# A shift by one row pair in SBUF, issued as two copies of 112 and 15 rows in place of one of 127, in a fused adaLN block with attention and an expert FFN

### What is the reference?

```python
h = _layernorm(x) * (1 + ca) + sa                      # ca, sa, ga ... from silu(c) @ wmod
x = x + ga * attn(h)
h = _layernorm(x) * (1 + cb) + sb
x = x + gb * ffn(h)

def attn(h):
    x = conv1d(h, conv_w, taps=3, padding="SAME") + conv_b     # (2, 1024, 384)
    q, k, v = split(x, 3)                                      # blocks of 128 tokens, W = 128
    qh, kh, vh = q @ wq + bq, k @ wk + bk, v @ wv + bv         # 16 heads of 64
    p = softmax(causal(qh @ kh.T / 8))                         # within a block of 128
    return (p @ vh) @ wo @ proj_w                              # with their biases

def ffn(h):
    base = h @ base_w.T + base_b
    combine = top-2 of softmax(h @ router_w.T), renormalised   # 16 experts
    return base + 0.5 * einsum(combine, h @ A.T, B)            # rank 64
```

### What was edited?

Each shift by one partition is issued as two copies, of the first 112 rows and of the other 15, on the same semaphore, whose count grows from 2 to 3 copies per shift (1 to 2 at a batch's edge). The bytes and the places are the same. SCHEDULE is written anew: the same stages, in another order on the engines.

```diff
     SCHEDULE = """
-        sh:0:0 na:0:0 na:1:0 ht:0:1 ht:0:2 nb:0:0 rp:0:0 sh:0:1 nb:1:0 tz:0:0 sil:0:0 hs:0:1 hs:0:2 ht:0:0 row:0:0
-        ht:0:3 hs:0:0 cols:0:0 hs:0:3 sp:0:0 sp:0:3 tt:0:1 vb:0:0 c:0:12 sp:0:17 sp:0:1 wt:0:0 tt:0:2 sh:1:0 lw:0:0
...
+        ht:0:1 sh:0:0 na:0:0 ht:0:2 rp:0:0 nb:0:0 tz:0:0 na:1:0 ht:0:0 nb:1:0 sil:0:0 hs:0:1 hs:0:2 sh:0:1 row:0:0
+        hs:0:0 wt:0:0 tt:0:1 tt:0:2 tt:0:0 sh:1:0 ht:0:3 cols:0:0 hs:0:3 lw:0:0 xl:2:0 sp:0:0 sp:0:3 vb:0:0 tt:0:3
...
     """
...
-    EARLY = 2
+    EARLY, SPREAD = 2, 112
...
         def shifted_by(j, h):
 
-            return 16 * sum(1 if (first_of(i) if h == 0 else last_of(i)) else 2 for i in range(j % 2, j + 1, 2))
+            return 16 * sum(2 if (first_of(i) if h == 0 else last_of(i)) else 3 for i in range(j % 2, j + 1, 2))
...
                     if n == 0:
                         sp.wait_ge(xn_ready, 2 * j + 2)
-                        sp.dma_start(t_of(j, 0)[1:P], own[0:P - 1]).then_inc(t_shifted[0][j % 2], 16)
+                        sp.dma_start(t_of(j, 0)[1:SPREAD + 1], own[0:SPREAD]).then_inc(t_shifted[0][j % 2], 16)
+                        sp.dma_start(t_of(j, 0)[SPREAD + 1:P], own[SPREAD:P - 1]).then_inc(t_shifted[0][j % 2], 16)
                         if not first_of(j):
                             sp.dma_start(t_of(j, 0)[0:1], before[P - 1:P]).then_inc(t_shifted[0][j % 2], 16)
...
-                        sp.dma_start(t_of(j, 3)[0:P - 1], own[1:P]).then_inc(t_shifted[1][j % 2], 16)
+                        sp.dma_start(t_of(j, 3)[0:SPREAD], own[1:SPREAD + 1]).then_inc(t_shifted[1][j % 2], 16)
+                        sp.dma_start(t_of(j, 3)[SPREAD:P - 1], own[SPREAD + 1:P]).then_inc(t_shifted[1][j % 2], 16)
                         if not last_of(j):
                             sp.dma_start(t_of(j, 3)[P - 1:P], after[0:1]).then_inc(t_shifted[1][j % 2], 16)
```

More of the change, by code:

```diff
@@ L65, in bass_adaln_block @@
     SCHEDULE = """
-        sh:0:0 na:0:0 na:1:0 ht:0:1 ht:0:2 nb:0:0 rp:0:0 sh:0:1 nb:1:0 tz:0:0 sil:0:0 hs:0:1 hs:0:2 ht:0:0 row:0:0
-        ht:0:3 hs:0:0 cols:0:0 hs:0:3 sp:0:0 sp:0:3 tt:0:1 vb:0:0 c:0:12 sp:0:17 sp:0:1 wt:0:0 tt:0:2 sh:1:0 lw:0:0
-        tt:0:0 tt:0:3 sp:0:18 sp:0:4 wt:0:1 tt:1:1 tt:1:2 tt:1:0 vb:0:1 wt:0:2 c:0:48 na:2:0 yv:0:0 row:0:2 ht:1:0
-        sp:0:2 sp:0:6 sp:0:19 c:0:12 yv:0:1 c:0:24 nb:2:0 sp:0:5 hs:1:0 c:0:24 y:0:0 y:0:1 yv:0:2 cols:0:2 tt:1:3
-        tt:2:1 tt:2:0 c:0:24 qk:0:4 qk:0:1 qk:0:5 pick:0:1 qk:0:0 qk:0:3 y:0:2 pick:0:0 hs:1:1 hs:1:2 hs:1:3 ht:1:1
@@ L71, in bass_adaln_block @@
[L71 to L110, removed]
@@ L111, in bass_adaln_block @@
-        pv:7:3 lr:6:0 ro:6:0 rw:6:0 wo:7:0 pr:7:0 l2a:7:0 G:6:0 pr:7:1 l2a:7:1 l2b:7:0 hs2:7:0 G:6:1 gh:6:0 fb:6:0
-        fb:6:1 fb:7:0 l2b:7:1 hs2:7:1 lr:7:0 gh:6:1 lr:7:1 gbb:6:0 gbb:7:0 ro:7:0 ro:7:1 rw:7:0 rw:7:1 fb:7:1 gh:7:0
-        gh:7:1 G:7:0 G:7:1 fl:6:0 fl:6:1 fl:7:0 fl:7:1
+        ht:0:1 sh:0:0 na:0:0 ht:0:2 rp:0:0 nb:0:0 tz:0:0 na:1:0 ht:0:0 nb:1:0 sil:0:0 hs:0:1 hs:0:2 sh:0:1 row:0:0
+        hs:0:0 wt:0:0 tt:0:1 tt:0:2 tt:0:0 sh:1:0 ht:0:3 cols:0:0 hs:0:3 lw:0:0 xl:2:0 sp:0:0 sp:0:3 vb:0:0 tt:0:3
@@ new lines, in bass_adaln_block @@
+        sp:0:17 sp:0:1 sp:0:18 sp:0:4 c:0:24 tt:1:1 wt:0:1 tt:1:2 tt:1:0 lx:0:0 c:0:24 sh:1:1 sh:2:0 wt:0:2 vb:0:1
+        na:2:0 yv:0:0 sp:0:2 hs:1:0 sp:0:6 sp:0:19 yv:0:1 row:0:2 sp:0:5 xl:3:0 c:0:36 nb:2:0 y:0:0 ht:1:0 c:0:12
+        y:0:1 c:0:48 yv:0:2 cols:0:2 qk:0:1 qk:0:0 qk:0:4 lm:0:0 hs:1:1 hs:1:2 tt:1:3 tt:2:1 pick:0:1 ht:1:1 ht:1:2
+        tm:2:0 qk:0:3 qk:0:5 ht:1:3 pick:0:0 y:0:2 hs:1:3 qk:0:7 tt:2:0 na:3:0 m:0:0 v:0:3 s:0:0 tt:2:2 qk:0:2
+        c:1:36 th:2:0 nz:0:0 c:1:24 e:0:0 yv:1:0 pj:0:0 c:1:36 sh:2:1 nb:3:0 s:0:1 tt:2:3 m:0:1 v:0:1 qk:0:6 ph:0:0
@@ new lines, in bass_adaln_block @@
+        yv:1:1 e:0:1 y:1:0 y:1:1 lt:0:0 lt:0:1 row:0:3 pk:0:0 bias:0:0 nz:0:1 tm:2:1 pj:0:1 cols:0:1 pk:0:1 m:0:2
+        v:0:0 v:0:2 s:0:2 th:2:1 qk:1:5 ph:0:1 pick:0:2 e:0:2 nz:0:2 qk:1:4 qk:1:0 m:0:3 sp:0:9 xr:0:0 qk:1:1 ls:0:0
+        s:0:3 pv:0:0 yv:1:2 sh:3:0 ph:0:2 tt:3:1 tt:3:0 sp:0:8 nz:0:3 c:1:12 e:0:3 c:1:36 c:2:36 pick:0:3 pv:0:1
+        c:2:12 qk:1:6 yv:2:0 m:1:0 s:1:0 th:3:0 y:1:2 ph:0:3 tt:3:2 qk:1:2 fbias:0:0 qk:1:3 e:1:0 c:2:48 yv:2:1
+        pv:0:2 m:1:1 qk:1:7 s:1:1 tz:3:1 v:1:2 pick:0:4 y:2:0 sp:0:7 tt:3:3 c:2:12 sh:3:1 nz:1:0 c:2:24 pv:0:3
@@ new lines, in bass_adaln_block @@
+        pick:0:5 na:4:0 e:1:1 yv:2:2 v:1:0 m:1:2 th:3:1 v:1:1 c:2:12 xl:4:0 nz:1:1 lb:0:0 s:1:2 tm:3:0 xr:1:0 tm:3:1
+        ph:1:0 wo:0:0 qk:2:1 v:1:3 pr:0:0 nb:4:0 pr:0:1 y:2:1 y:2:2 ra:0:0 tz:4:0 e:1:2 sp:0:10 lb:0:1 tt:4:1 nz:1:2
+        m:1:3 ph:1:1 s:1:3 qk:2:0 l2a:0:0 sh:4:0 qk:2:3 qk:2:5 pv:1:0 c:3:36 e:1:3 l2b:0:0 xl:5:0 c:3:12 tt:4:0
+        yv:3:0 qk:2:4 ph:1:2 hs2:0:0 nz:1:3 qk:2:7 m:2:0 sp:0:11 wt:0:3 pv:1:1 s:2:0 v:2:2 qk:2:6 na:5:0 e:2:0
+        ph:1:3 c:3:36 m:2:1 sh:4:1 c:3:12 yv:3:1 tm:4:0 pv:1:2 nz:2:0 tt:4:2 s:2:1 lr:0:0 th:4:0 qk:2:2 e:2:1 y:3:0
@@ new lines, in bass_adaln_block @@
+        fb:0:0 ro:0:0 nz:2:1 nb:5:0 y:3:1 m:2:2 v:2:3 v:2:1 pv:1:3 sp:0:20 ra:0:1 tt:4:3 rw:0:0 ph:2:0 G:0:0 s:2:2
+        c:3:12 yv:3:2 c:3:36 gbb:0:0 tm:4:1 tt:5:1 tt:5:0 v:2:0 th:4:1 qk:3:5 sh:5:0 wo:1:0 xl:6:0 qk:3:1 qk:3:4
+        pr:1:0 sp:0:12 qk:3:0 wt:0:4 gh:0:0 ph:2:1 fb:0:1 pr:1:1 l2a:1:0 c:4:24 G:0:1 c:4:24 tm:5:0 e:2:2 m:2:3
+        y:3:2 th:5:0 ra:0:2 nz:2:2 na:6:0 s:2:3 qk:3:3 e:2:3 l2b:1:0 sp:0:21 yv:4:0 qk:3:2 m:3:0 hs2:1:0 nz:2:3
+        ph:2:2 pv:2:0 sh:5:1 fl:0:0 tt:5:2 s:3:0 v:3:2 nb:6:0 v:3:0 gh:0:1 c:4:36 gbb:1:0 c:4:12 e:3:0 yv:4:1 pv:2:1
@@ new lines, in bass_adaln_block @@
+        sp:0:13 qk:3:6 ph:2:3 fb:1:0 sh:6:0 tt:5:3 m:3:1 s:3:1 wt:0:5 tt:6:1 y:4:0 y:4:1 nz:3:0 pv:2:2 qk:3:7 th:5:1
+        tm:5:1 lr:1:0 e:3:1 sp:0:22 v:3:3 xl:7:0 ro:1:0 fl:0:1 s:3:2 m:3:2 rw:1:0 v:3:1 ph:3:0 G:1:0 tt:6:0 qk:4:1
+        c:4:12 pv:2:3 yv:4:2 nz:3:1 c:4:24 rb:0:0 c:4:12 e:3:2 fb:1:1 xr:2:0 na:7:0 gh:1:0 qk:4:4 qk:4:0 m:3:3
+        wo:2:0 s:3:3 ph:3:1 th:6:0 y:4:2 tm:6:0 c:5:24 G:1:1 qk:4:5 tt:6:2 qk:4:2 c:5:24 nb:7:0 pv:3:0 yv:5:0 gh:1:1
+        e:3:3 nz:3:2 fl:1:0 pr:2:0 pr:2:1 l2a:2:0 nz:3:3 v:4:0 qk:4:3 ph:3:2 sh:6:1 l2b:2:0 m:4:0 s:4:0 y:5:0 qk:4:7
@@ new lines, in bass_adaln_block @@
+        pv:3:1 hs2:2:0 tt:6:3 fl:1:1 nz:4:0 gbb:2:0 e:4:0 qk:4:6 ph:3:3 m:4:1 c:5:24 tm:6:1 th:6:1 v:4:1 s:4:1
+        c:5:24 yv:5:1 e:4:1 tt:7:1 fb:2:1 pv:3:2 sh:7:0 y:5:1 nz:4:1 rb:1:0 lr:2:0 qk:5:0 qk:5:1 s:4:2 ro:2:0 tt:7:0
+        rw:2:0 v:4:2 pv:3:3 c:5:24 m:4:2 xr:3:0 ph:4:0 tt:7:2 yv:5:2 qk:5:5 c:5:24 th:7:0 G:2:0 qk:5:4 e:4:2 wo:3:0
+        tz:7:1 fb:2:0 v:4:3 ph:4:1 m:4:3 c:6:12 gh:2:0 y:5:2 c:6:12 s:4:3 c:6:12 yv:6:0 qk:5:3 sh:7:1 tm:7:0 c:6:24
+        nz:4:2 c:6:36 pr:3:0 pr:3:1 G:2:1 e:4:3 yv:6:1 nz:4:3 ph:4:2 m:5:0 l2a:3:0 gh:2:1 pv:4:0 e:5:0 y:6:0 nz:5:0
@@ new lines, in bass_adaln_block @@
+        s:5:0 l2b:3:0 qk:5:6 qk:5:2 fl:2:0 s:5:1 qk:5:7 ph:4:3 m:5:1 hs2:3:0 pv:4:1 qk:6:0 y:6:1 tt:7:3 qk:6:1
+        fl:2:1 e:5:1 nz:5:1 qk:6:4 v:5:0 m:5:2 ph:5:0 s:5:2 th:7:1 rb:2:0 gbb:3:0 pv:4:2 fb:3:1 e:5:2 lr:3:0 ro:3:0
+        v:5:1 v:5:3 rw:3:0 ra:0:3 pv:4:3 nz:5:2 fb:3:0 s:5:3 m:5:3 ph:5:1 qk:6:5 qk:6:2 c:6:48 sp:0:14 e:5:3 G:3:0
+        tm:7:1 v:5:2 ra:0:4 yv:6:2 wo:4:0 s:6:0 xr:4:0 m:6:0 ph:5:2 qk:6:6 pv:5:0 nz:5:3 pr:4:0 gh:3:0 e:6:0 c:7:48
+        nz:6:0 pr:4:1 yv:7:0 pv:5:1 qk:6:7 ph:5:3 m:6:1 s:6:1 qk:6:3 c:7:12 y:6:2 y:7:0 yv:7:1 c:7:48 e:6:1 l2a:4:0
@@ new lines, in bass_adaln_block @@
+        pv:5:2 ph:6:0 G:3:1 m:6:2 yv:7:2 c:7:36 v:6:1 xl:8:0 ra:0:5 nz:6:1 v:6:3 sp:0:15 y:7:1 s:6:2 gh:3:1 pv:5:3
+        fl:3:0 e:6:2 nz:6:2 l2b:4:0 ph:6:1 v:6:0 qk:7:1 qk:7:5 m:6:3 s:6:3 hs2:4:0 gbb:4:0 wo:5:0 sp:0:16 qk:7:4
+        qk:7:0 qk:7:2 ph:6:2 fl:3:1 e:6:3 nz:6:3 lr:4:0 ro:4:0 m:7:0 rw:4:0 pv:6:0 qk:7:3 s:7:0 G:4:0 qk:7:7 v:6:2
+        rb:3:0 xr:5:0 nz:7:0 fb:4:1 e:7:0 pv:6:1 m:7:1 s:7:1 y:7:2 ph:6:3 G:4:1 pr:5:0 gh:4:0 pr:5:1 qk:7:6 fb:4:0
+        e:7:1 l2a:5:0 pv:6:2 ph:7:0 nz:7:1 l2b:5:0 m:7:2 s:7:2 v:7:0 hs2:5:0 v:7:2 pv:6:3 gh:4:1 ph:7:1 xl:9:0 e:7:2
@@ new lines, in bass_adaln_block @@
+        xr:6:0 fl:4:0 nz:7:2 wo:6:0 lr:5:0 ro:5:0 s:7:3 m:7:3 pr:6:0 pr:6:1 rw:5:0 l2a:6:0 ph:7:2 pv:7:0 nz:7:3
+        fl:4:1 e:7:3 l2b:6:0 ph:7:3 pv:7:1 G:5:0 hs2:6:0 v:7:1 gh:5:0 G:5:1 fb:5:1 fb:5:0 gbb:5:0 pv:7:2 v:7:3
+        xr:7:0 pv:7:3 lr:6:0 gh:5:1 ro:6:0 wo:7:0 rw:6:0 fl:5:0 pr:7:0 G:6:0 l2a:7:0 pr:7:1 fl:5:1 l2b:7:0 gh:6:0
+        l2a:7:1 fb:6:0 fb:6:1 hs2:7:0 l2b:7:1 G:6:1 hs2:7:1 gh:6:1 fb:7:0 lr:7:0 gbb:6:0 gbb:7:0 lr:7:1 ro:7:0
+        ro:7:1 rw:7:0 rw:7:1 fb:7:1 gh:7:0 gh:7:1 G:7:0 G:7:1 fl:6:0 fl:6:1 fl:7:0 fl:7:1
```

### Where does the old version spend its time?

One profiled execution on the slowest core, in us unless ns is written; L12 is line 12 of the kernel. 1 busy time (PEld: TensorE's weight loads), 2 busy tenths in 40 slices (PEclk: granted clock), 3 DMA queues, 4 the chain that ended last, 5 costly groups with the idle time before them and its releaser, 6 DMA issues.

```text
span 611.3 us, 12229 instructions
## 1 busy us (share of the span) xinstructions
PE 444.3 (73%) x4540; PEld 284.0 (46%) x4540; DVE 397.6 (65%) x716; ACT 329.0 (54%) x1064; POOL 370.3 (61%) x407
## 2 busy tenths in 40 slices
PE   4357567665597674688765984877599899997696
PEld 4124346444365552355634633544466475544243
DVE  5237755465489985979544872473689979773671
ACT  0036335456486984559264654362797889652220
POOL 6246615436262966858176956393758898995741
PEclk8669887968788996879967997979699999998899
DMA  8134006986967846295076566287675866674343
GB/s 347 71 109 163 9 27 259 93 104 115 155 155 112 181 66 77 68 209 121 19 103 105 106 85 90 68 173 81 144 125 137 127 157 111 125 134 105 57 80 105
DMA packets 154379, 71.45 MB, mean 117 GB/s; under 512 B 143168, under 2 KB 143424, under 8 KB 153936
## 3 DMA queue, kind: packets, MB, share of 16 engines
q1 hardware_dynamic: 154176, 70.65, 58.7%
q10 hardware_dynamic: 144, 0.02, 0.0%
HBM read 26.63 MB, written 4.19 MB: 50 GB/s over the span
## 4 chain that ended last, share of the span: by engine, by line
DMA 18%; DVE 16%; POOL 13%; SPq 7%; PE 7%; issue 3%; ACT 3%; ACTq 0%; POOLq 0%; DVEq 0%
DMA xt<-xa 8%; DMA h<-h 3%; POOL prob L696 3%; PE S L1178 2%; DMA TT<-t 2%; DVE p L1068 2%; SPq L569 2%; DMA pt<-p 2%; DVE xn L1111 2%; DVE qk L1047 2%; DMA gT<-g 2%; DMA out_dram<-xb 1%; DVE nm L1062 1%; PE C L1178 1%; POOL G L734 1%
## 5 line engine op out<-in xcount | busy, mean ns | idle before, releaser
L840 ACT ACTIVATE prob<-S,nms 128x128 f32<-128x128 f32 x256 | 90.2, 378 | 3.4 <-DVE p L1068 2.5
L1305 PE MATMUL C<-TT,cw 128*128 128x128 f16 x1152 | 77.9, 230 | 13.6 <-DMA TT<-t 8.3
L1305 PEld LDWEIGHTS C<-TT,cw 128*128 128x128 f16 x1152 | 72.1, 104 | 21.7 <-DMA TT<-t 8.6
L1178 PE MATMUL F<-btw,gT 128*128 128x512 f16 x336 | 74.7, 379 | 3.1 <-DMA gT<-g 2.9
L1178 PE MATMUL C<-cv,pw 128*128 128x256 f16 x384 | 59.1, 304 | 21.5 <-DVE qk L1047 7.1
L696 POOL TENSOR_TENSOR prob<-prob,rinv 128x1024 f32<-128x1024 f32 x32 | 68.1, 2129 | 10.3 <-DVE rinv L1073 10.1
L814 ACT ACTIVATE qk<-C,bqk 128x256 f16<-128x256 f32 x128 | 52.9, 489 | 17.1 <-PE C L1178 16.8
L1068 DVE SCALAR_TENSOR_TENSOR p<-prob,p 128x1024 f16<-128x1024 f32 x32 | 48.4, 1513 | 18.1 <-ACT p L849 18.0
L1047 DVE SCALAR_TENSOR_TENSOR qk<-C,bqk,qk 128x256 f16<-128x256 f32 x128 | 54.1, 471 | 4.9 <-ACT qk L814 4.9
L840 ACT ACTIVATION_READ_ACCUMULATOR prob<-S,nms 128x1 f32 x256 | 55.5, 217 | 0.0
L1178 PEld LDWEIGHTS C<-cv,pw 128*128 128x128 f16 x384 | 38.7, 108 | 35.6 <-issue 20.9
(11 more groups left out here) (215 smaller groups left out, 986.1 us busy)
## 6 DMA issues: line engine op xcount, KB each, us to landing
xa<-in_x_dram SPq DMA_DIRECT2D x10, 512.0 KB, 4.3
xt<-xa SPq DMA_DIRECT2D x16, 254.0 KB
wmb<-in_wmod_dram SPq DMA_DIRECT2D x1, 3072.0 KB, 10.6
xb<-in_x_dram SPq DMA_DIRECT2D x6, 512.0 KB, 4.5
out_dram<-xb SPq DMA_DIRECT2D x12, 256.0 KB, 2.4
cw_raw<-in_cw_dram SPq DMA_DIRECT2D x3, 768.0 KB, 10.7
raw<-in_cw_dram SPq DMA_DIRECT2D x3, 768.0 KB, 5.6
wma<-in_wmod_dram SPq DMA_DIRECT2D x4, 512.0 KB, 6.7
```

Of the source, the lines that this page charges most:

```text
L840: ins = nc.scalar.activation(prob[:, i % 2, h], S[i % len(S)][h // 4][:, (h % 4) * P:(h % 4 + 1) * P], ACT.Exp, bias=nms[:, i % 2, h:h + 1 ...
L1178: ins = nc.tensor.matmul(dst, stat(a), mov(b), start=first and i == 0, stop=last and i == 2)
L1305: ins = nc.tensor.matmul(bank_c[:, at:at + P], cw[:, i, a, c, t, :], TT[:, j % 2, t // 2, b, t % 2, c, :], start=step % (3 * DC) == 0, sto ...
```

### How long did it take before?

| what | value |
|---|---|
| time, median of 2 runs | 614.23 us (613.46 to 614.99) |
| time of the profiled execution | 613.11 us, its span 611.3 us |
| TensorE busy | 444.3 us (73%) |
| VectorE / ScalarE / GpSimd busy | 397.6 / 329.0 / 370.3 us (65% / 54% / 61%) |
| mean granted clock of TensorE | 0.876 |
| GpSimd idle before L647 (tap 3), ended by the shifted copy | 71.8 us in 7 waits, longest 13.8 |
| GpSimd idle before L640 (tap 0), ended by the shifted copy | 50.2 us in 6 waits, longest 10.5 |
| the shifted copies' share of the chain that ended last | 8% |
| stretch 460 to 560 us, TensorE busy | 92.37 us of 100 |
| issue of a 127-row copy on the queue, median | 0.66 us |
| issue of the one-row copy behind it, median | 4.1 to 4.3 us |

### What happened to the run time?

New time over old: 0.825, so faster.

The changed kernel takes 506.70 us (505.96 to 507.45, 2 runs) against 614.23 us before: ratio 0.825, 95% interval 0.818 to 0.832. That is 107.5 us less, where 31 were forecast. Times and ratios here are of runs in the chip's faster state; one run of the kernel with split copies in the old order, 509.03 us, fell in the slower one and is left out.

What follows compares the result with a forecast made beforehand. Up to about 450 us latency, not any engine, was taken to bound the kernel: GpSimd waits for shifted copies. Sum: 614 - 34 (copies) + 3 (issues) - 4 (one-row copies) + 5 (other chains) = 584, taken as 583 us, range 565 to 603.

Steps and rivals of the forecast that it cites:

- the mechanism and the new duration: Shifted copies: 127 rows run on one DMA engine, 112 spread over the engines; the pair lands in 3 to 5 us.
- the order of stages: New SCHEDULE: counted as neutral to slightly good, since it can start dependents earlier; no us in the sum.
- Four such copies lie on the chain that set the end: Between 220 and 326 us: four 127-row copies at 12.5 to 13.3 us each, 51 us together.
- four times 8.5 us: Shifted copies on the chain: four, each about 8.5 us shorter once split, 34 us saved.
- 4 for the one-row copies: Queue behind the long copy: one-row copies, holding it 4 us, should be issued sooner, some 4 us back.
- 3 for issues: Sixteen shifts, one added issue of about 0.65 us each, 10 us in all; perhaps 3 us lost on the chain.
- 5 for other chains: Once a copy lands early, VectorE and GpSimd work and transposes hold the same stretch, eating 5 us.

### Why was the prediction wrong?

**What decided the outcome.** A copy of 127 rows ran on one of sixteen DMA engines for 12.5 us, and while it did, transposes and other DMAs issued behind it were held back too, even from another queue. All sixteen such copies cost time, 6.7 us each on average. Splitting them took out the whole 107 us: with the split alone, in the old order of stages, the kernel took 504.30 us (the changed kernel 506.70), and with the new order alone 614.69.

**Right: the mechanism and the new duration.** That the 127 rows ran on one engine and 112 would spread was read from a DMA share of 0.07, one sixteenth, while one copy was in flight. A kernel with 113 and 14 rows took 597.39 us, with 112 and 15 rows 506.70. The pair was expected to land in 3 to 5 us, and its copies took 3.1 and 2.6 (the 15 rows alone were put at 1.5). I expected 112 rows to spread because 112 is a multiple of 16; that reason was too narrow, for with 126 and 1 rows the kernel took 505.54 us.

**Right: the order of stages was neutral.** Alone it changed the time by +0.3% (interval +0.1 to +0.6%).

**The step that failed: "Four such copies lie on the chain that set the end", and so four times 8.5 us.** The sum put the other twelve shifts at nothing. I took the recorded chain (the work that ended last, followed back from the end) for the whole span, but it covered only the last two thirds of it. The page before says so, to whoever adds up its shares by engine, which come to 67%:

```profile
DMA 18%; DVE 16%; POOL 13%; SPq 7%; PE 7%; issue 3%; ACT 3%; ACTq 0%; POOLq 0%; DVEq 0%
```

The shares of the page after add up to 100. And up to 201 us the chain of the kernel before has one piece (start us, us, what):

```profile
1 pieces in order of time: start us, us, what
200.56 0.66 DVE bsw L1024
```

Nine of the sixteen shifts stand before that. (A kernel of the same speed, the one with only the new order, has a chain that reaches back to the start: it gives the shifted copies 18.4% of 612.2 us, 113 us, where the page before had 8%.) Between two kernels with the same order, one with whole and one with split copies, the lead of the second at the same instruction had grown to 55.9 us by the time the tenth shift was issued (220.34 against 164.41 us): more than half of the gain, and in my sum it was zero. With only the first eight shifts made slow again (113 rows) the kernel took 554.48 us, 47.8 more; with only the last eight, 548.69 us, 42.0 more.

The early cost could have been read before. The queue's timeline of the kernel before, at the start (start us, us the issue took):

```profile
9.60 0.75 SPq L522 DMA_DIRECT2D xt<-xa  x1
12.78 7.10 SPq L530 DMA_DIRECT2D xt<-xa  x1
19.92 9.99 SPq L532 DMA_DIRECT2D xt<-xa  x1
29.95 0.62 SPq L522 DMA_DIRECT2D xt<-xa  x1
30.61 9.32 SPq L524 DMA_DIRECT2D xt<-xa  x1
39.97 1.05 SPq L482 DMA_DIRECT2D pw_raw<-in_pw_dram  x2
```

Three slow copies are issued in the first 31 us (at 9.60, 12.78 and 29.95). The second of them takes 7.1 us to issue behind the first, the one-row copies behind them take 10.0 and 9.3 us, and the next weight load starts at 39.97 us. With the copies split and the same order it starts here:

```profile
17.61 1.05 SPq L482 DMA_DIRECT2D pw_raw<-in_pw_dram  x2
```

**The second error: a slow copy under another name.** Where the chain was recorded, I counted the pieces named after the copy. From 220 to 359 us that was enough: my terms (34 for the copies and 4 for the one-row copies, less 3 for issues and 5 for other chains) come to 30 us, and the lead grew by 29.9 (55.9 to 85.8). That the two agree so closely is partly luck, for the single terms were not measured. The landings of the last three shifted copies are not in the chain by name, and there the lead grew by another 21.5 us. They are in it as what was held behind them. The chain of the kernel before at the last shift, and then of the kernel with split copies in the same order:

```profile
414.00 0.67 SPq L530
...
414.76 14.23 DMA TT<-t
```

```profile
314.55 0.89 SPq L531
...
316.44 5.42 DMA TT<-t
```

The same transpose lands after 14.23 us behind the slow copy and after 5.42 behind the split ones. I had given this 4 us ("the one-row copies ... should be issued sooner"). To test it, a copy of 127 rows that nothing waits for was put behind each split shift: 617.61 us, 110.9 more, while the same idle copies with 112 rows gave 508.53. Holding one DMA engine sixteen times is enough for a cost as large as the whole gain, without any engine that waits for the copies.

**Other chains closing in.** I took 5 us off for this over the four copies counted. Over the whole kernel each slow copy of 127 rows cost 6.7 us of the roughly 9.5 by which it got shorter, so about 2.8 us a shift were, on balance, absorbed. This term was of the right kind but too small, at 1.25 us a copy; with the right size the sum would have moved further from the measured time, so it was not what failed.

**What stays open.** What the latency for GpSimd's subtraction would cost by itself, with no engine held, was not tried. That the held engine is enough for a cost of this size is shown; that the waiting subtraction adds nothing to it isn't. With eight slow copies issued by ScalarE the kernel took 557.01 us and with the same eight on the sync engine's queue 548.69; most of that difference has no explanation here. Nor do the runs say whether a transpose waits for its share on the busy engine or for its issue; both were late.

### What carries over to other kernels?

Look at the row count of every DMA that isn't 128 rows. If no number from about 14 to 16 divides it, cut it in two (126 and 1 rows, with 14 as divisor, did as well as 112 and 15 here; 122 and 5, with 2, cost 36.5 us; nothing between was tried). Price a DMA on one engine by everything issued in its time, transposes first, whoever issues them, and not by its own consumer. Before summing from the chain that ended last, add up its shares: if they don't come to about 100% (67% here), it covers part of the span only, and a cost that recurs in every stage has to be multiplied by all its occurrences.

### What did the runs show of the hardware?

- Cost by rows on one engine, above the changed kernel: with real shifts, 113 rows 5.7 us a shift (90.7 us in 16), and 61 rows on each of two engines 2.3; with copies that nothing waits for, 127 rows 6.9 us and 61 rows 1.9.
- A copy with 61 rows on each of two engines (122 rows) landed in 6.59 us at a DMA share of 0.13; 127 rows on one engine took 12.5 to 13.3 us, at a share of 0.07 where nothing else was in flight.
- In the kernel before, issuing a one-row copy behind one slow copy took about 4 us (4.14, 3.95 and 4.09), and behind two 8 to 10 us (9.99, 9.32 and 8.44), against 0.55 us behind a spread copy. A second slow copy took 7.10 us to issue behind the first.
- The queue of another engine was no way around a held DMA engine: 557.01 us with the slow copies of chunks 4 to 7 issued by ScalarE, 548.69 us with them on the sync engine's queue.
- With a transpose pending behind a slow copy the DMA share read 0.88 while 37 GB/s moved.
